# Gated delta net and six local-attention layers on eight cores: VectorE transposes in the triangular inverse, host-laid weights, a later table step

**Trace summary.** One profiled execution on the slowest core, in us unless ns is written; L12 is line 12 of the kernel. 1 busy time (PEld: TensorE's weight loads), 2 busy tenths in 40 slices (PEclk: granted clock), 3 DMA queues, 4 the chain that ended last, 5 costly groups with the idle time before them and its releaser, 6 DMA issues.

```text
span 803.3 us, 26833 instructions; the slowest of 8 cores (784.8 to 803.3 us)
## 1 busy us (share of the span) xinstructions
PE 717.5 (89%) x11090; PEld 558.1 (69%) x11090; DVE 519.3 (65%) x1015; ACT 485.2 (60%) x866; POOL 489.5 (61%) x500
## 2 busy tenths in 40 slices
PE   6889998999999999865999999799899999999875
PEld 3468887777777877633677776577677767777654
DVE  2586664566556431256788878588778778788941
ACT  2666554454454331133688877588778778787755
POOL 1486566464455311236888797578778878877730
PEclk9999997899999995697999999899999999999997
DMA  7600000000000000000433434333242343331230
GB/s 192 187 2 2 3 2 5 2 2 3 3 2 2 2 3 2 0 27 1 113 98 95 113 102 108 88 94 99 71 127 80 104 132 93 95 81 50 72 82 17
DMA packets 44528, 47.40 MB, mean 59 GB/s; under 512 B 17146, under 2 KB 28536, under 8 KB 44408
## 3 DMA queue, kind: packets, MB, share of 16 engines
q1 hardware_dynamic: 43208, 44.12, 20.5%
q10 hardware_dynamic: 1200, 1.57, 0.7%
HBM read 21.03 MB, written 0.26 MB: 27 GB/s over the span
## 4 chain that ended last, share of the span: by engine, by line
PE 65%; issue 10%; POOL 8%; ACT 8%; DVE 6%; DMA 1%; SPq 0%; DVEq 0%; ACTq 0%; POOLq 0%
PE banks L170 59%; PE banks L180 6%; ACT arena L1231 2%; POOL arena L1458 2%; POOL arena L1465 1%; POOL arena L865 1%; DVE arena L759 1%; ACT arena L666 1%; DMA arena<-in_A_log 1%; POOL arena L1484 1%; ACT arena L1282 1%; DVE arena L1335 1%; POOL arena L1471 1%; DVE arena L821 1%; ACT arena L659 1%
## 5 line engine op out<-in xcount | busy, mean ns | idle before, releaser
L170 PE MATMUL banks<-arena 64*64 64x32 f32 (+7 forms) x10242 | 614.5, 255 | 55.6 <-issue 18.4
L170 PEld LDWEIGHTS banks<-arena 64*64 64x64 f32 (+4 forms) x10242 | 462.0, 138 | 172.9 <-issue 116.8
L180 PE MATMUL banks<-arena 128*128 128x128 f32 x848 | 123.8, 284 | 27.8 <-POOL arena L1465 8.7
L180 PEld LDWEIGHTS banks<-arena 128*128 128x128 f32 x848 | 98.4, 144 | 69.7 <-issue 26.2
L1458 POOL TENSOR_TENSOR arena<-arena 128x1024 f32<-128x1024 f32 x48 | 113.6, 2371 | 38.6 <-DVE arena L1324 22.5
L1465 POOL TENSOR_TENSOR arena<-arena 128x1024 f32<-128x1024 f32 x48 | 90.2, 1902 | 39.3 <-DVE arena L267 39.3
L865 POOL TENSOR_TENSOR arena<-arena 128x128 f32<-128x128 f32 x96 | 51.0, 534 | 87.9 <-DVE arena L759 82.1
L759 DVE SCALAR_TENSOR_TENSOR arena<-banks,arena 128x128 f32<-128x128 f32 x192 | 66.3, 349 | 51.6 <-ACT arena L666 42.4
L1224 ACT ACTIVATE arena<-banks 128x1024 f32<-128x1024 f32 x48 | 49.2, 1026 | 72.3 <-PE banks L170 72.3
L1324 DVE TENSOR_TENSOR arena<-banks,arena 128x1024 f32<-128x1024 f32 x48 | 58.6, 1221 | 34.8 <-ACT arena L1224 34.7
L1335 DVE TENSOR_TENSOR arena<-banks,arena 128x512 f32<-128x512 f32 x96 | 61.4, 682 | 5.2 <-ACT arena L1224 5.2
(11 more groups left out here) (109 smaller groups left out, 686.8 us busy)
## 6 DMA issues: line engine op xcount, KB each, us to landing
arena<-arena SPq DMA_DIRECT2D x144, 128.0 KB, 2.4
arena<-in_Wqkv SPq DMA_DIRECT2D x18, 512.0 KB, 4.4
arena<-arena SPq DMA_DIRECT2D x84, 64.0 KB, 2.1
arena<-in_Wo SPq DMA_DIRECT2D x6, 512.0 KB
arena<-in_W SPq DMA_DIRECT2D x6, 341.0 KB
arena<-in_Wv ACTq DMA_DIRECT2D x1, 768.0 KB, 10.2
arena<-in_Wg SPq DMA_DIRECT2D x1, 768.0 KB, 6.1
arena<-in_Wo SPq DMA_DIRECT2D x1, 768.0 KB, 8.1
```

Of the source, the lines that this page charges most:

```text
L170: return e.matmul(o, lhsT, rhs, start=start, stop=stop, skip_group_check=True)
L180: return e.transpose(o, i, mat["ident"][0:n, 0:n])
```

**Old kernel.**

- time, median of two runs: 806.42 us (797.13 and 815.71)
- the profiled execution: 805.11 us
- its span, slowest core: 803.3 us (cores 784.8 to 803.3)
- busy share of the span: PE, DVE, ACT, POOL: 89%, 65%, 60%, 61%
- mean granted TensorE clock, slowest core: 0.954
- chain that ended last, by engine: PE 65%, issue 10%, POOL 8%, ACT 8%, DVE 6%, DMA 1%
- DMA packets: 44528, of which 17146 under 512 B

**Task.**

```python
def step(S, inp):                      # _gated_delta_net, 12 heads, keys 64, values 128
    qt, kt, vt, bt, gt = inp
    S = S * jnp.exp(gt)[..., None, None]
    kv = jnp.einsum('bhk,bhkv->bhv', kt, S)
    delta = (vt - kv) * bt[..., None]
    S = S + jnp.einsum('bhk,bhv->bhkv', kt, delta)
    ot = jnp.einsum('bhk,bhkv->bhv', qt, S)
    return (S, ot)
...
    x = x + _L0_attn_ref(_layernorm(x, axis=-1), ...)   # q, k, v: projection, causal filter of 4 taps, silu
    x = x + _L0_ffn_ref(_layernorm(x, axis=-1), ...)
# _L0_ffn_ref: 6 layers of dimension 128, 16 heads of 64, window 32, rotary tables
for i in range(DEPTH):
    x = attn_layer(shift_tokens(x), Wqkv[i], q_scale[i], k_scale[i], Wo[i]) + x
    x = ffn_layer(shift_tokens(x), ln_g[i], ln_b[i], W1[i], b1[i], W2[i], b2[i]) + x
```

**Change tried.** The inverse keeps one form by TensorE. For the first five levels, where blocks stay within 32x32, T and R are each other's transpose in blocks of 32x32, and VectorE's block transpose makes the missing one. The first form of T is the transpose of R, instead of a TensorE product with the identity and a mask. `level_tr` makes T alone below the last level and R alone at the last, so `copy_tr` reads 128 columns instead of 256, and `turn_t` makes R from T after levels 1 to 4. The masked product below the last level is held without its empty half. The rope tables of the first layer are made by GpSimd in the thirteenth round instead of the seventh, at the end of its list. The host lays out weights so that one load replaces several: gates 5 to 1, constants 2 to 1, filters 3 to 1, q/k/v projections 3 to 1, and 14 to 2 per layer for the output and feed-forward weights.

```diff
@@ -191,22 +192,31 @@
         eps_all, minus_half, half_log = arena.take(1), arena.take(1), arena.take(1)
 
         ln_var, ln_root = arena.take(NTILE), arena.take(NTILE)
-        weights = [{"qkv": arena.take(3 * INNER), "out": arena.take(8, DIM), "w1": arena.take(2 * FF), "w2": arena.take(3, DIM),
-                    "ln": arena.take(2), "b1": arena.take(6), "b2": arena.take(1), "rope": arena.take(4, NBLK, DH)}]
+        
+        def weights_in(a):
+
+            W = {"qkv": a.take(3 * INNER), "out": a.take(8, DIM), "rest": a.take(REST), "rope": a.take(4, NBLK, DH)}
+            r = Arena(arena_t, COLS, a.at - REST - 4 * NBLK * DH)
+            return W | {"w1": r.take(2 * FF), "w2": r.take(3, DIM), "ln": r.take(2), "b1": r.take(6), "b2": r.take(1)}
+
+        weights = [weights_in(arena)]
...
@@ -227,8 +237,8 @@
         MB_buf, DT2_buf, NP_buf = arena.ring(1, GRP, 2, CHUNK), arena.ring(2, GRP, 2, CHUNK), arena.ring(4, GRP, 2, CHUNK)
 
         QM_buf = arena.ring(3, GRP, CHUNK)
-        TR_buf = arena.ring(3, 2 * GRP * CHUNK + CHUNK // 2)
-        YH_buf = {lv: arena.ring(1, GRP, CHUNK) for lv in range(1, LEVELS)}
+        T_buf, R_buf = arena.ring(3, GRP, CHUNK), arena.ring(3, GRP, CHUNK)
+        YH_buf = {lv: arena.ring(1, GRP, CHUNK if lv == LEVELS - 1 else CHUNK // 2) for lv in range(1, LEVELS)}
         V_buf, RHS_buf, U_buf = arena.ring(3, GRP, GDV), arena.ring(1, GRP, GDV), arena.ring(2, GRP, GDV)
         SG_buf, OSQ_buf, OG_buf, OT_buf = arena.ring(2, GRP, GDV), arena.ring(1, GRP, GDV), arena.ring(2, GRP, GDV), arena.ring(2, GRP, P)
         ss_buf, so_buf, qkc_buf, kdc_buf = arena.ring(2, 2 * GRP), arena.ring(2, GRP), arena.ring(2, 2, 2 * GRP), arena.ring(2, GRP)
...
@@ -276,27 +286,20 @@
 
 
 
-        N_GATE, N_W1, N_W2 = 5, 3, 6
+        N_GATE, N_W1, N_W2 = 1, 3, 2
 
         def setup_sp(e):
             e.dma_start(mats, dram["c_mats"]).then_inc(sg("ld_mats"), 16)
             e.dma_start(x1, dram["xT"]).then_inc(sg("ld_x"), 16)
-            e.dma_start(w_gate[:, 0:GH], dram["Wgk"]).then_inc(sg("ld_gate"), 16)
-            e.dma_start(w_gate[:, GH:2 * GH], dram["Wb"]).then_inc(sg("ld_gate"), 16)
-            e.dma_start(gate_bias[0:1, 0:GH], dram["dt_bias"].unsqueeze(0)).then_inc(sg("ld_gate"), 16)
-            e.dma_start(gate_bias[0:1, GH:2 * GH], dram["b_b"].unsqueeze(0)).then_inc(sg("ld_gate"), 16)
-            e.dma_start(a_log, dram["A_log"].partition_broadcast(P)).then_inc(sg("ld_gate"), 16)
-            e.dma_start(small, dram["c_small"]).then_inc(sg("ld_small"), 16)
-            e.dma_start(levels, dram["c_level"]).then_inc(sg("ld_small"), 16)
-            for name, tile in (("conv_q", conv_q), ("conv_k", conv_k), ("conv_v", conv_v)):
-                e.dma_start(tile, dram[name].rearrange("(c p) k -> p c k", p=P)).then_inc(sg("ld_w2"), 16)
+            e.dma_start(gate_in, dram["gate_in"]).then_inc(sg("ld_gate"), 16)
+            e.dma_start(masks, dram["c_masks"]).then_inc(sg("ld_small"), 16)
+            e.dma_start(conv, dram["conv"]).then_inc(sg("ld_w2"), 16)
             e.dma_start(w_g, dram["Wg"].rearrange("c (g n) -> c g n", g=NGRP)).then_inc(sg("ld_w1"), 16)
-            e.dma_start(w_o, dram["Wo"].rearrange("(h d) n -> d h n", d=GDV)).then_inc(sg("ld_w1"), 16)
+            e.dma_start(w_o, dram["Wo"].rearrange("d (h n) -> d h n", n=DIM)).then_inc(sg("ld_w1"), 16)
             e.dma_start(g_norm, dram["g_norm_weight"].unsqueeze(1)).then_inc(sg("ld_w1"), 16)
 
         def setup_loads_act(e):
-            for name, off, width in (("Wq", 0, 256), ("Wk", 256, 256), ("Wv", 512, 512)):
-                e.dma_start(w_all[:, :, off:off + width], dram[name].rearrange("c (g n) -> c g n", g=NGRP)).then_inc(sg("ld_w2"), 16)
+            e.dma_start(w_all, dram["w_all"].rearrange("c (g n) -> c g n", g=NGRP)).then_inc(sg("ld_w2"), 16)
 
         def by_group(v):
 
...
@@ -449,10 +451,13 @@
             return flat(v[:, 2 * k:2 * k + 2, :])
 
         def t_of(i):
-            return of(TR_buf, i)[:, 0:GRP * CHUNK].rearrange("p (r n) -> p r n", r=GRP)
+            return of(T_buf, i)
 
         def r_of(i):
-            return of(TR_buf, i)[:, GRP * CHUNK:2 * GRP * CHUNK].rearrange("p (r n) -> p r n", r=GRP)
+            return of(R_buf, i)
+
+        def lower(v, lv):
+            return left(v, lv) if lv == LEVELS - 1 else v.rearrange("p r (m w) -> p r m w", w=1 << lv)
 
         def conv_bank(k):
             return k % 2
...
@@ -536,13 +541,10 @@
             if there(i):
                 QM, T = of(QM_buf, i), t_of(i)
                 freed(e, NITEM, banks)
-                after(e, "v_qm" if lv == 0 else "v_t1" if lv == 1 else f"a_e{lv - 1}", i)
+                after(e, "v_t1" if lv == 1 else f"a_e{lv - 1}", i)
                 for r in range(GRP):
                     for q in range(2):
-                        if lv:
-                            m = mm(e, psum[halves(q), 4, r * 32:(r + 1) * 32], QM[halves(q), r, :], left(T, lv)[halves(q), r])
-                        else:
-                            m = mm(e, psum[halves(q), 4, r * 64:(r + 1) * 64], QM[halves(q), r, :], ident64[halves(q)])
+                        m = mm(e, psum[halves(q), 4, r * 32:(r + 1) * 32], QM[halves(q), r, :], left(T, lv)[halves(q), r])
                 m.then_inc(sg(f"p_y{lv}"), 1)
 
         def level_tr(e, i, lv, *banks):
@@ -554,10 +556,12 @@
                 if lv == 1:
                     after(e, "g_r1", i)
                 for r in range(GRP):
-                    for q in range(2 if lv < LEVELS - 1 else 0):
-                        mm(e, psum[halves(q), 5, r * 32:(r + 1) * 32], R[halves(q), r, :], left(YH, lv)[halves(q), r])
                     for q in range(2):
-                        m = mm(e, psum[halves(q), 5, (GRP + r) * 32:(GRP + r + 1) * 32], YH[halves(q), r, :], right(R, lv)[halves(q), r])
+                        o = psum[halves(q), 5, r * 32:(r + 1) * 32]
+                        if lv < LEVELS - 1:
+                            m = mm(e, o, R[halves(q), r, :], lower(YH, lv)[halves(q), r])
+                        else:
+                            m = mm(e, o, YH[halves(q), r, :], right(R, lv)[halves(q), r])
                 m.then_inc(sg(f"p_w{lv}"), 1)
 
         def state(i, q):
...
@@ -698,16 +702,8 @@
             if there(i):
                 freed(e, NITEM, banks)
                 after(e, f"p_w{lv}", i)
-                if lv < LEVELS - 1:
-
-                    w = 1 << lv
-                    step = GRP * CHUNK + w
-                    to = of(TR_buf, i)[:, 0:2 * step].rearrange("p (a x) -> p a x", a=2)[:, :, 0:GRP * CHUNK]
-                    to = to.rearrange("p a (m two w) -> p a m two w", two=2, w=w)[:, :, :, 0, :]
-                    e.activation(to, psum[:, 5, 0:256].rearrange("p (a m w) -> p a m w", a=2, w=w), ACT.Copy).then_inc(sg(f"a_e{lv}"), 1)
-                else:
-
-                    e.activation(right(r_of(i), lv), psum[:, 5, 128:256].rearrange("p (r m w) -> p r m w", r=GRP, w=1 << lv), ACT.Copy).then_inc(sg(f"a_e{lv}"), 1)
+                to = left(t_of(i), lv) if lv < LEVELS - 1 else right(r_of(i), lv)
+                e.activation(to, psum[:, 5, 0:128].rearrange("p (r m w) -> p r m w", r=GRP, w=1 << lv), ACT.Copy).then_inc(sg(f"a_e{lv}"), 1)
 
         def silu_v(e, i, *banks):
             if there(i):
...
@@ -792,10 +788,15 @@
 
         def first_level(e, i, *banks):
             if there(i):
-                freed(e, NITEM, banks)
-                after(e, "p_y0", i)
-                after(e, f"p_y{LEVELS - 1}", i - len(TR_buf))
-                e.tensor_tensor(t_of(i), psum[:, 4, 0:256].rearrange("p (r n) -> p r n", r=GRP), bc_at(level_of[:, 0, :], 1, GRP), ALU.mult).then_inc(sg("v_t1"), 1)
+                after(e, "g_r1", i)
+                after(e, f"p_y{LEVELS - 1}", i - len(T_buf))
+                e.transpose(flat(t_of(i)), flat(r_of(i))).then_inc(sg("v_t1"), 1)
+
+        def turn_t(e, i, lv, *banks):
+
+            if there(i):
+                after(e, f"a_e{lv}", i)
+                e.transpose(flat(r_of(i)), flat(t_of(i)))
 
         def unit_minus(e, i, *banks):
             if there(i):
@@ -809,7 +810,7 @@
                 freed(e, NITEM, banks)
                 after(e, f"p_y{lv}", i)
                 after(e, f"p_w{lv}", i - len(YH_buf[lv]))
-                e.tensor_tensor(left(of(YH_buf[lv], i), lv), psum[:, 4, 0:128].rearrange("p (r m w) -> p r m w", r=GRP, w=1 << lv),
+                e.tensor_tensor(lower(of(YH_buf[lv], i), lv), psum[:, 4, 0:128].rearrange("p (r m w) -> p r m w", r=GRP, w=1 << lv),
                                 bc_at(left(level_of[:, lv:lv + 1, :], lv)[:, 0], 1, GRP), ALU.mult).then_inc(sg(f"v_h{lv}"), 1)
 
         def rhs_dve(e, i, q, *banks):
...
@@ -997,26 +995,17 @@
                 if ly:
 
                     e.wait_ge(sg("g_prep"), ly)
-                e.dma_start(qk_scale[:, 0, :], dram["q_scale"][ly].partition_broadcast(P)).then_inc(s, 16)
```

(76 more changed lines are left out.)

**Estimate beforehand.** It took TensorE, the busiest engine, to bound the recurrent stage; 28 us there, 3 in setup and 1 from the tables made about 32 us off some 800, predicting 768 us, range 752 to 787.

**After the run.** The kernel now needs 2.7% more time.

The changed kernel takes 824.11 us (median of 11 runs) against 802.57 us for the kernel before (median of 10): slower, at a ratio of 1.0272, 95% interval 1.022 to 1.0323. The profiled execution took 818.02 us, with a span of 816.2 us on its slowest core. Times are medians of all runs of a kernel, while a ratio compares it with the kernel before as run beside it (medians of 802.6 to 805.5 us) and leaves out the runs in which the cores of one die ran longer at a lower clock.

What follows compares the result with a forecast made beforehand.

Steps and rivals of the forecast that it cites:

- Step 1: Recurrent (delta) stage: TensorE is busiest, so removed matmuls, about 39 us at most, count for 70 to 75 per cent, 28 us.
- Step 2: Recurrent stage: four added VectorE transposes per item, estimated from a 0.43 us subtraction, 21 us in all, with room for them.
- the way to a slower end: Twelve rounds: VectorE transposes above 1.5 us hold up taps and masks, each round grows 2 us, about 825 us; slower: 0.03.
- Step 3: Setup: one gate load instead of five should free some 3 us before TensorE's run that opens the first round.
- Step 4: Rope tables moved to a round where GpSimd has little left: a gain of 1 to 2 us.
- Step 5: Layer stage: TensorE work stays and loads are off the chain of waits, so fewer descriptors give about nothing.

**Why the prediction was wrong.**

**The main cause.** The kernel got slower because the matmuls that the change removed had kept TensorE busy in two stretches of each delta round in which it otherwise waits for VectorE. Without them TensorE is busy 1.97 and 1.76 us of 3 there instead of 2.58 and 2.39, and its clock falls to 1.2 GHz behind the one or the other: 69 times between 80 and 300 us over the eight cores, against 11 times in the kernel before. The granted clock from 80 to 330 us went from 0.955 to 0.82 (medians of the cores), and the delta stage from 310.6 to 324.4 us. With as many matmuls of the same shapes issued again, their results read by nobody, and all else as changed, the clock fell 7 times and was 0.99, the delta stage 301.8 us and the time 786.1 us, against 824.1 us for the change and about 803 us for the kernel before.

The Trainium skill's "TensorE: Matmul & The Clock Gate" says in Part 1 that "the default state is throttled, and activity releases the throttle", and under "A second HAM failure mode: psum-queue depth-cycling" that in a bf16 kernel frequent brief idle times between groups of matmuls made the clock alternate between its two levels. By that, a change that takes work out of TensorE's light stretches can cost time. The trace agrees: on core 0 of the changed kernel no listed wait of TensorE from 80 to 300 us is longer than 1.2 us, and around the first light stretch of one round the mean clock of five windows of 3 us is 1.00, 1.00, 0.54, 0.89 and 1.00.

**Step 1, "TensorE is the busiest engine, so its work is paid almost whole": failed twice.** First, in price. The prediction took 0.035 to 0.045 us for a removed instruction, the price in groups issued back to back, and 70 to 75 per cent of it as saved. The next rows are two rounds at a granted clock of 1.00 (core 0; columns: length, then busy us and instructions of PE, PEld, DVE, ACT and POOL, granted clock, DMA share, GB/s). First the changed kernel with the products by the identity issued again, so that of TensorE's removed work only the second form's products are missing; below it the same two rounds of the kernel with the new loads and tables and the inverse as before:

```profile
117.26:137.04 19.78, 18.09 (x309) 15.17 (x307) 14.46 (x38) 10.90 (x31) 12.66 (x21) 1.00 0.01 3
137.04:158.53 21.49, 18.98 (x313) 15.63 (x311) 14.59 (x38) 11.38 (x32) 12.67 (x21) 1.00 0.01 2
```

```profile
115.46:136.45 20.99, 19.91 (x373) 17.03 (x371) 13.62 (x33) 11.61 (x31) 12.73 (x22) 1.00 0.01 3
136.45:158.68 22.23, 20.79 (x377) 17.48 (x375) 13.53 (x33) 12.09 (x32) 12.72 (x21) 1.00 0.01 2
```

64 instructions fewer save 1.21 and 0.74 us a round, 0.019 and 0.012 us each; the rest turned into waits (PE idle went from 1.08 and 1.44 us to 1.69 and 2.51). At that price all 960 would have given some 12 to 18 us, an estimate, and not 28. Second, and larger, the prediction held the clock constant. It had read 1.00 in both of its stretches of 40 us and named nothing that kept it there. In place of 28 us saved, the inverse cost time: the delta stage took 302.7 us with the old inverse and 324.4 us with the new one, both with the new loads and tables.

**Step 2, VectorE's transposes at about 0.43 us each, with room for them: right.** They measured 0.437 us, and the kernel that holds all of them beside the old amount of TensorE work had full rounds of 23.46 us, as the kernel before (23.2 to 23.7), and a delta stage of 301.8 us against 302.7 with the inverse as before. TensorE's waits for VectorE were the same in these two (4.8 and 4.0 us in the one, 4.9 and 4.0 in the other, at the two places, one core each, 80 to 300 us). So the way to a slower end that the prediction named, transposes above 1.5 us that hold up the taps, isn't what happened; that it would have given about 825 us, near the measured 824.1, is chance.

**Step 3, setup 3 us shorter: wrong in sign.** One gate load instead of five did take the gates off the chain, but x became its first piece: with fewer issues ahead of it SyncE's first large load, the gate projection, went out at 3.8 us instead of 13.3, and x landed 11.19 us after its issue instead of 6.0 (slowest cores). The start of GpSimd's first 128x512 operation, taken as the end of the setup, came 3.6 us later (38.3 against 34.7 us). With SyncE's large loads and ScalarE's load of the q, k and v projections held back until x had landed, x took 4.34 us and that start came at 32.0 us. Which of the two queues delays x is not shown: ScalarE's first load goes out at 0.73 us in both kernels, though it is now one load of 1,536 KB instead of three. Nor did the gain carry through: the delta stage of that run was 7.1 us longer. The Trainium skill's "DMA: Bandwidth & Descriptors" says under "Issuing engines are not separate DMA queues" that loads of all issuing engines end up on the same 16 DMA engines and interleave; the trace agrees as far as it can, since holding back ScalarE's load and SyncE's together took 6.85 us off the load of x.

**Step 4, the later table step 1 to 2 us: too small.** The loads and the table step without the new inverse took 794.35 us, a ratio of 0.9848, though their setup was 3.5 us longer: the delta stage was 7.9 us shorter. The kernel before shows where. Around its table step, core 0, columns as above:

```profile
122.00:125.00 3.00, 3.00 (x60) 2.60 (x59) 2.27 (x5) 2.05 (x6) 3.00 (x5) 1.00 0.00 0
125.00:128.00 3.00, 1.04 (x11) 0.67 (x10) 1.51 (x4) 0.89 (x4) 2.75 (x5) 0.96 0.09 22
128.00:131.00 3.00, 2.81 (x40) 2.50 (x42) 0.42 (x1) 0.60 (x1) 1.03 (x3) 0.50 0.00 0
131.00:134.00 3.00, 3.00 (x32) 2.60 (x28) 1.69 (x5) 0.98 (x3) 0.31 (x1) 0.50 0.02 5
```

GpSimd is full for 3 us, TensorE waits 2.2 us for it and drops to 1.04 us of 3, and the clock is at 0.50 in the windows that follow. All eight cores of the kernel before have such a stretch at 0.50, 13.7 or 17.1 us long, that begins between 127.8 and 132.0 us; with the tables made later, and the inverse as before, no core has one of that length. The two rounds around the table step took 43.2 us instead of 51.2 (medians of the cores), which is the whole gain of the delta stage. It is the same effect as the main cause, this time removed by the change. Loads and table step weren't run apart, so that the loads have no part in it is argued, not shown.

**Step 5, nothing in the layer stage: right in the sum, not shown in its parts.** It took 444.9 us against 445.4, with 23,009 DMA packets instead of 44,528. But with the inverse as before, the new loads and tables had 440.5 us there, 4.9 us less, and with the removed matmuls issued again it was 441.0. So the loads may have given some 5 us that the changed kernel lost again; each figure is from one execution, and no run says why.

**What stays open.** With the products by the identity alone issued again the kernel took 803.9 us, with the second form's alone 832.5 us, and the clock fell in the light stretch that was left; with both stretches filled it held. Whether fewer or cheaper instructions in the second one would do wasn't tried, nor was a round order that gives TensorE real work there.

**What to carry to other kernels.**

In this kernel work taken off the busiest engine was worth about half of its back-to-back price or less where that engine waited next to it: look at the place in the round, not at the sum. Before taking matmuls out, find the stretches in which TensorE is lightest and see whether the removed ones stand there; if so, move real work there with the same change, or reckon with a clock that falls and costs more than the saving, as here. When loads are merged, hold the large ones back until what the first step needs has landed: here x landed 5 us later though it was issued at the same time. That alone did not shorten the whole kernel beyond its noise.

**What the runs showed of the hardware.**

The same two filler matmuls a round gave 829.4 us ahead of the masked products and 807.5 us ahead of the state update: where they stood was worth 22 us. The mean clock doesn't rank kernels by itself: with four fillers a round it was 0.855 from 80 to 330 us and the time 851.3 us, with the products by the identity issued again 0.86 and 803.9 us. The four fillers are more work and stood outside the light stretch; how much of the difference is their price was not measured apart. A wait of TensorE need not be long: 2.2 us of waiting for GpSimd in the kernel before were followed by 13.7 to 17.1 us at 1.2 GHz, and the waits of the changed kernel, 1.2 us at most on core 0, by stretches of up to 27.3 us.
